# Weight sums and scale on ScalarE, second normalisation on GpSimd, weight blocks loaded and turned earlier

### What does this kernel compute?

```python
def bit_quant(W):
    scale = clip(mean(abs(W), axis=-1, keepdims=True), 1e-05, None)
    return clip(round(W / scale), -1.0, 1.0) * scale

x = x + xattn(layernorm(x), ctx, ctx)
h = layernorm(x) * ln_gamma + ln_beta
shared = silu(h @ bit_quant(shared_w1).T) @ bit_quant(shared_w2).T
probs = softmax(h @ router_w.T)
e = argmax(probs)
routed = silu(h @ bit_quant(expert_w1[e]).T) @ bit_quant(expert_w2[e]).T
out = x + shared + max(probs) * routed
```

### What does the change do?

The sums of the absolute weights come from ScalarE, as accumulated outputs of three absolute-value activations in place of one. VectorE compares each weight block in one operation for w2 and leaves signs; ScalarE multiplies them by their scale. The variance term and the second normalisation move from VectorE to GpSimd, which does the normalisation right after the reciprocal root, ahead of the scatter. The weight blocks 1 to 8 are handled in turns 1, 3, ..., 15, and the blocks 2 to 8 are loaded in turns 0, 2, ..., 12. Context lines that are far from an edit are left out.

```diff
         w_sign = sb("w_sign", [P, 2, 2, FE], BF16)
-        w_sum = sb("w_sum", [P, 2, 4])
-        w2_sum = sb("w2_sum", [P, 2])
+        w_sum = sb("w_sum", [P, 2, 3])
         s2 = sb("s2", [P, 2])
         w1_rows = sb("w1_rows", [P, 2, FE], BF16)
-        w2_over = sb("w2_over", [P, 2, FE])
+        w2_signs = sb("w2_signs", [P, 2, FE], BF16)
         w2_rows = sb("w2_rows", [P, 2, FE])
...
         w_rows_done = sem("w_rows_done")
+        w2_scaled = sem("w2_scaled")
         w_turned = sem("w_turned")
...
         LATE = NCH + 2
-        LATER = {2 * e + 1: e for e in range(1, BLOCKS - 1)}
+        LATER = {2 * e - 1: e for e in range(1, BLOCKS)}
...
                     load_c(3 + k // 2)
-                if k in (2, 4, 6, 8, 10, 12):
-                    load_ffn_weights(1 + k // 2)
-                if k == 13:
-                    load_ffn_weights(BLOCKS - 1)
+                if k % 2 == 0 and k < 2 * BLOCKS - 4:
+                    load_ffn_weights(2 + k // 2)
...
+                pool.wait_ge(st2_chain, c * 4 + 4)
+                nc.gpsimd.tensor_scalar(w2var[:, :], mv2[:, :, 1], 1.0 + LN_EPS, LN_EPS * LN_EPS, ALU.mult, ALU.add).then_inc(stats2_done, 1)
                 pool.wait_ge(stats2_done, c + 1)
...
                 nc.gpsimd.tensor_tensor(rstd2[:, :], w2var[:, :], minus_half[:, :], ALU.pow).then_inc(rstd2_done, 1)
+
+            def normalise2(c, r):
+
+                pool.wait_ge(rstd2_done, c + 1)
+                for i in range(2):
+                    nc.gpsimd.tensor_scalar(rows[:, r, i, 0:D], rows[:, r, i, D:2 * D], mv2[:, i, 0:1], rstd2[:, i:i + 1],
+                                            ALU.subtract, ALU.mult).then_inc(n2_done, 1)
...
                 pool.wait_ge(row_done, c + 1)
+                pool.wait_ge(n2_done, (c + 1) * 2)
                 pool.wait_ge(token_done, c + 1)
...
                     scale2(c - 1, k - 1)
+                    normalise2(c - 1, 1 - r)
                 if has(k - 2):
...
                 pe.wait_ge(w_rows_done, e + 1)
+                pe.wait_ge(w2_scaled, e + 1)
                 for n in range(2):
...
                     last.then_inc(counts_done, 1)
-                    pe.wait_ge(attn_done, NT)
-                    turn_weights(BLOCKS - 1, AV)
                     return
...
-            def abs_and_sign(e):
-
+            def abs_and_sums(e):
+
+                j = e % 2
                 act.wait_ge(ffn_w_loaded[e], 16)
...
                     act.wait_ge(w_rows_done, e - 1)
-                fn(w_abs[:, e % 2].rearrange("p a b -> p (a b)"), w_in[:, e].rearrange("p a b -> p (a b)"), ACT.Abs, scale=2.0)
+                for n, (m, a, b) in enumerate(((0, 0, P), (0, P, FE), (1, 0, FE))):
+                    fn(w_abs[:, j, m, a:b], w_in[:, e, m, a:b], ACT.Abs, scale=2.0, accum_out=w_sum[:, j, n:n + 1])
+
+            def signs(e):
+
                 fn(w_sign[:, e % 2].rearrange("p a b -> p (a b)"), w_in[:, e].rearrange("p a b -> p (a b)"), ACT.Sign).then_inc(w_abs_done, 1)
+
+            def scale_w2(e):
+
+                j = e % 2
+                act.wait_ge(w_rows_done, e + 1)
+                if e >= 2:
+                    act.wait_ge(w_turned, e - 1)
+                fn(w2_rows[:, j, :], w2_signs[:, j, :], ACT.Copy, scale=s2[:, j:j + 1]).then_inc(w2_scaled, 1)
...
             keep_xT(1, 1, 1)
-            abs_and_sign(0)
+            abs_and_sums(0)
+            signs(0)
             q_hi(1, 1, 1)
...
             normalise(3, 1, 3)
+            scale_w2(0)
             keep_weights(0, ST[0])
...
                     keep_xT(c + 3, 1 - r, k + 3)
+                if k in LATER:
+                    scale_w2(LATER[k])
                 if has(k + 1):
...
                     fn(expo[:], shifted[:], ACT.Exp).then_inc(expo_done, 1)
-                if k == NCH + 1:
-                    keep_weights(BLOCKS - 1, AV)
                 if has(k):
...
                     keep_weights(LATER[k], AV)
-                if k + 2 in LATER:
-                    abs_and_sign(LATER[k + 2])
-                if k == NCH - 1:
-                    abs_and_sign(BLOCKS - 1)
+                if k + 1 in LATER:
+                    abs_and_sums(LATER[k + 1])
+                    signs(LATER[k + 1])
                 if has(k):
...
                 if k >= 1:
-                    dve.wait_ge(rstd2_done, c)
+                    dve.wait_ge(n2_done, c * 2)
                 for i in range(2):
...
                     v.bn_aggr(mv2[:, i, :], stats2[:, i, :]).then_inc(st2_chain, 1)
-
-            def variance2(c):
-                dve.wait_ge(st2_chain, c * 4 + 4)
-                v.tensor_scalar(w2var[:, :], mv2[:, :, 1], 1.0 + LN_EPS, LN_EPS * LN_EPS, ALU.mult, ALU.add).then_inc(stats2_done, 1)
-
-
-
-            def normalise2(c, r):
-
-                dve.wait_ge(rstd2_done, c + 1)
-                for i in range(2):
-                    v.tensor_scalar(rows[:, r, i, 0:D], rows[:, r, i, D:2 * D], mv2[:, i, 0:1], rstd2[:, i:i + 1],
-                                    ALU.subtract, ALU.mult).then_inc(n2_done, 1)
...
-            def quantise1(e):
+            def quantise(e):
...
                     dve.wait_ge(w_turned, e - 1)
-                v.tensor_reduce(w_sum[:, j, :], w_abs[:, j].rearrange("p l (c f) -> p (l c) f", f=P), X, ALU.add).then_inc(chain, 1)
-                dve.wait_ge(chain, n[0] + 1)
-                v.tensor_scalar(s1[:, 2 * e:2 * e + 2], w_sum[:, j, 0:2], 0.5 / D, 1e-5, ALU.mult, ALU.max).then_inc(chain, 1)
-                dve.wait_ge(chain, n[0] + 2)
+                v.tensor_scalar(s1[:, 2 * e:2 * e + 2], w_sum[:, j, 0:2], 0.5 / D, 1e-5, ALU.mult, ALU.max)
+                v.tensor_scalar(s2[:, j:j + 1], w_sum[:, j, 2:3], 0.5 / FE, 1e-5, ALU.mult, ALU.max).then_inc(chain, 1)
+                n[0] += 1
+                dve.wait_ge(chain, n[0])
                 for c in range(2):
...
                                            w_sign[:, j, 0, c * P:(c + 1) * P], ALU.is_gt, ALU.mult)
-                n[0] += 2
-
-            def quantise2(e):
-
-                j = e % 2
-                v.tensor_tensor(w2_sum[:, j:j + 1], w_sum[:, j, 2:3], w_sum[:, j, 3:4], ALU.add).then_inc(chain, 1)
-                dve.wait_ge(chain, n[0] + 1)
-                v.tensor_scalar(s2[:, j:j + 1], w2_sum[:, j:j + 1], 0.5 / FE, 1e-5, ALU.mult, ALU.max).then_inc(chain, 1)
-                dve.wait_ge(chain, n[0] + 2)
-                v.tensor_scalar(w2_over[:, j, :], w_abs[:, j, 1, :], s2[:, j:j + 1], s2[:, j:j + 1], ALU.is_gt, ALU.mult).then_inc(chain, 1)
-                dve.wait_ge(chain, n[0] + 3)
-                v.tensor_tensor(w2_rows[:, j, :], w2_over[:, j, :], w_sign[:, j, 1, :], ALU.mult).then_inc(w_rows_done, 1)
-                n[0] += 3
+                v.scalar_tensor_tensor(w2_signs[:, j, :], w_abs[:, j, 1, :], s2[:, j:j + 1], w_sign[:, j, 1, :],
+                                       ALU.is_gt, ALU.mult).then_inc(w_rows_done, 1)
...
             q_lo(2, 0)
-            quantise1(0)
-            quantise2(0)
+            quantise(0)
             for half in range(2):
...
                 if k == NCH:
-                    normalise2(c - 2, r)
                     denominators(c * 2 - 1)
...
                     aggregate2(c - 1, k - 1)
-                    variance2(c - 1)
                     gate_sum(c - 2)
...
                 if k == NCH + 1:
-                    normalise2(c - 2, r)
-                    quantise1(BLOCKS - 1)
-                    quantise2(BLOCKS - 1)
                     pick_top(c - 2)
...
                     x_moments(c + 4, r, k + 4)
-                if has(k - 2):
-                    normalise2(c - 2, r)
                 if has(k + 4):
...
                     aggregate2(c - 1, k - 1)
-                    variance2(c - 1)
-                if k + 2 in LATER:
-                    quantise1(LATER[k + 2])
                 if k + 1 in LATER:
-                    quantise2(LATER[k + 1])
+                    quantise(LATER[k + 1])
```

### What does the profiler show before the change?

How to read it: one execution, slowest core, us unless ns; L and a number is a source line. 1 busy time by engine, 2 the same in 40 slices (tenths; PEclk the granted TensorE clock), 3 DMA queues, 4 the chain that set the end, 5 groups by cost and what they waited for, 6 DMA issues and landing times.

```text
span 275.9 us, 9971 instructions
## 1 busy us (share of the span) xinstructions
PE 228.1 (83%) x3342; PEld 194.4 (70%) x3342; DVE 200.2 (73%) x782; ACT 168.7 (61%) x428; POOL 124.8 (45%) x205
## 2 busy tenths in 40 slices
PE   8457999999999999999999988643069999999930
PEld 5235778778888877878878767532049999999930
DVE  5685779989998999998988789538723665576530
ACT  2534687787777787686784764512246787788710
POOL 6481202445535534553542445244201676666771
PEclk9955999999999999999999999955556999999995
DMA  6569776776676667555756710011322444444100
GB/s 185 156 144 281 182 218 155 194 215 193 153 182 194 170 143 225 149 133 150 183 109 156 201 42 22 23 39 42 114 79 57 122 135 126 129 136 133 48 37 0
DMA packets 66561, 36.93 MB, mean 134 GB/s; under 512 B 37438, under 2 KB 60098, under 8 KB 66512
## 3 DMA queue, kind: packets, MB, share of 16 engines
q1 hardware_dynamic: 63728, 29.94, 43.1%
q0 software_dynamic: 2784, 6.37, 6.4%
HBM read 20.47 MB, written 16.27 MB: 133 GB/s over the span
## 4 chain that ended last, share of the span: by engine, by line
PE 33%; DVE 14%; DMA 10%; issue 8%; ACT 4%; POOL 4%; POOLq 1%; SPq 1%; DVEq 0%; ACTq 0%
PE bank L892 9%; DMA rows_by_expert<-rows,dest 6%; PE bank L671 4%; DVE negmax L1157 3%; PE bank L874 3%; PE bank L879 3%; DMA in_rows<-rows_by_expert 2%; PE bank L634 2%; POOL out L585 2%; PE bank L613 2%; PE bank L608 2%; DVE rows L1177 2%; PE bank L864 2%; PE bank L702 1%; ACT e_t L978 1%
## 5 line engine op out<-in xcount | busy, mean ns | idle before, releaser
L585 POOL DMA_INDIRECT out<-o_rows,o_idx x39 | 38.3, 983 | 36.4 <-DVE o_idx L1471 26.0
L978 ACT ACTIVATE e_t<-bank,lne 128x512 f32<-128x512 f32 x64 | 42.2, 687 | 8.2 <-PE bank L658 8.0
L1157 DVE TENSOR_REDUCE negmax<-bank 128x8 bf16<-128x512 f32 x64 | 41.5, 680 | 1.6 <-PE bank L634 1.2
L558 POOL DMA_INDIRECT rows_by_expert<-rows,dest x32 | 32.1, 1005 | 21.2 <-POOL rows L546 12.9
L892 PE MATMUL bank<-t,g 128*128 128x128 f32 (+1 forms) x312 | 40.7, 286 | 0.0
L671 PE MATMUL bank<-v_t,e_t 128*64 128x18 f32 x1024 | 35.3, 212 | 6.0 <-ACT e_t L978 5.7
L671 PEld LDWEIGHTS bank<-v_t,e_t 128*64 128x64 f32 x1024 | 32.7, 138 | 8.2 <-issue 5.5
L892 PEld LDWEIGHTS bank<-t,g 128*128 128x128 f32 x312 | 38.0, 199 | 0.0
L654 PE MATMUL bank<-negmaxT,sel 128*128 128x128 bf16 x256 | 34.6, 221 | 0.0
L658 PE MATMUL bank<-q_t,k_t 128*128 128x64 f16 x512 | 34.6, 193 | 0.0
L658 PEld LDWEIGHTS bank<-q_t,k_t 128*128 128x128 f16 x512 | 31.4, 99 | 2.0 <-issue 0.3
(11 more groups left out here) (163 smaller groups left out, 540.4 us busy)
## 6 DMA issues: line engine op xcount, KB each, us to landing
qk_terms<-qk_hl SPq DMA_DIRECT2D x64, 128.0 KB, 2.4
in_rows<-rows_by_expert SPq DMA_DIRECT2D x39, 130.0 KB
q_t<-qk_terms SPq DMA_DIRECT2D x16, 256.0 KB
k_t<-qk_terms SPq DMA_DIRECT2D x64, 64.0 KB
w_in<-in_ffn SPq DMA_DIRECT2D x9, 256.0 KB, 3.6
rows_by_expert<-zeros SPq DMA_DIRECT2D x8, 130.0 KB, 2.5
x_all<-in_x SPq DMA_DIRECT2D x4, 256.0 KB, 4.1
c_t<-in_ctx SPq DMA_DIRECT2D x4, 256.0 KB, 3.8
```

The costliest lines, as they stand in the source:

```text
L558: nc.gpsimd.indirect_dma_start(by_expert, bass.IndirectOffsetOnAxis(ap=dest[:, r, i:i + 1], axis=0), rows[:, r, i, :], None).then_inc(scat ...
L585: nc.gpsimd.indirect_dma_start(out, bass.IndirectOffsetOnAxis(ap=o_idx[:, r, i:i + 1], axis=0), o_rows[:, r, i, :], None, bounds_check=TOK ...
L978: fn(e_t[:, i, hh].rearrange("p a b c -> p (a b c)"), ST[hh][:, :], ACT.Exp, bias=lne_col, scale=SCALE).then_inc(e_done[hh], 1)
L1157: v.tensor_reduce(negmax[:, i, 8 * hh:8 * hh + 8], A[hh][:, :].rearrange("p (a b) -> p a b", b=S), X, ALU.max, negate=True).then_inc(max_d ...
```

### How long did it take before?

| what | value |
|---|---|
| median of 3 runs | 275.53 us (274.49 to 276.35) |
| the profiled execution's own time | 277.68 us |
| its span in the profile | 275.9 us |
| PE (TensorE) busy | 228.1 us, 83% |
| DVE (VectorE) busy | 200.2 us, 73% |
| ACT (ScalarE) busy | 168.7 us, 61% |
| POOL (GpSimd) busy | 124.8 us, 45% |

### What happened to the run time?

Slower: a run takes 3.4% more time than it did.

The changed kernel is slower: its median is 287.02 us (282.66 to 291.32, 10 runs) against 275.57 us (274.49 to 276.87, 10 runs), a ratio of 1.034 with a 95% interval of 1.029 to 1.039. The profiled execution took 286.53 us and its span is 284.8 us, 8.9 us more than the span before.

The account below looks back on a forecast made before the run. With TensorE and VectorE both nearly full, relieving VectorE could return only TensorE's idle time, some 4 us. Terms: -3 loop, -0.5 drain, -0.1 last turn, +0.5 GpSimd, sum -3.1 us, giving 272.4 us, range 268.5 to 276.5.

Parts of the forecast that it names:

- GpSimd gains about 1.2 us per turn on 48% busy: In the loop, GpSimd takes about 1.2 us more work per turn, estimated from its other operations; no time cost there.
- I expect 3 us from the loop: In the loop, relieving VectorE saves 3 us, two thirds of TensorE's idle time of some 4 us.
- The argument that VectorE can give back no more than TensorE's idle time: In steady turns, relieving VectorE returns at most TensorE's idle time, 0.5 to 1.1 us in 20, some 4 us overall.
- The drain, forecast 0.5 us shorter: As the loop drains, the normalisation no longer queues on VectorE, saving 0.5 us.
- Taking the quantisation out of VectorE's last turn: In the last turn 2.5 us leaves VectorE's chain, but routing's matmul ended only 0.1 us earlier, so 0.1 us saved.
- GpSimd's passes were forecast to add 0.5 us there: In the last turn, GpSimd's two normalisations take perhaps 0.5 us longer.
- The rival named for "slower": GpSimd's 1 us normalisations delay scatter and VectorE's residual, slowing VectorE: 0.3 us per turn, tail 1 us, 279 us; chance 0.12.

### Why was the prediction wrong?

It forecast 272.4 us, and the kernel took 287.02, the wrong way and outside the range.

**The main cause is the second normalisation on GpSimd.** With it and its variance back on VectorE, and all the rest of the change kept, the time was 0.992 of that before (0.986 to 0.998; the medians of all runs are equal, 276.55 us); with it alone moved, in the kernel before, 1.043 (1.038 to 1.047). The whole change measured 1.034.

**How it costs.** GpSimd works through one list in order, and the two passes hold it for 1.57 us per turn, ahead of the scatter and of the factor with which ScalarE normalises a later chunk. That factor's start slips from 4.0 to 5.9 us after the start of rstd, the reciprocal root. Seven steady turns, all at the full clock, took 68.5 us with the normalisation on VectorE and 71.3 in the changed kernel. With two passes of the same form on GpSimd whose results nobody reads, and the real normalisation on VectorE, they took 70.4; letting TensorE wait for those passes too added nothing (70.5). So of these 2.7 us the held list has 1.9 and the late result 0.1; the cause of the rest is open. With only one of the two passes on GpSimd the same turns took 68.8 us and the drain 26.6, where the kernel before has 69.5 and 26.6: the list had room for 0.8 us per turn and not for 1.6. Which item behind the passes matters was not isolated. The chain of waits points at the factor, then ScalarE's list, then the exponentials, and ScalarE's wait for the factor stands in the traces of all five kernels measured with two passes on GpSimd, and of none of the other three. In the drain, three turns in which little other work overlaps, it was 25.9 us with the normalisation on VectorE, 28.2 with the spare passes, 30.9 with TensorE's wait as well, 31.0 in the changed kernel; the mean clock there was 0.90, 0.86, 0.75 and 0.69, so part of these steps is the clock.

**The step that failed: "GpSimd gains about 1.2 us per turn on 48% busy".** The sum gave this work no cost in the loop, because GpSimd was idle for half of it. The size was too small, 1.8 us per turn (9.6 to 13.3 us of each 20), but the error was to take idle time for slack. The idle time stood in the wrong places. In the steady stretch from 84 to 160 us GpSimd had waited 14.6 us for VectorE's moments, ahead of rstd, and 17.2 us ahead of the count updates, late in its list. The added 14.0 us of work did fit into the latter (17.2 fell to 3.1 us), but the scatter and the factor stand between the passes and that wait, and nothing took up the delay of those.

**"I expect 3 us from the loop" also failed, for VectorE.** The 3 us were two thirds of TensorE's idle time in the loop. With the weights' work off it and the normalisation kept, VectorE's busy time in eight steady turns fell by 3.9 us, from 70.7 to 66.8, and the turns themselves by 0.65 us, from 78.90 to 78.25. Over the loop from the first chunk's rstd to the last's it was 0.9 us (144.7 to 143.8), where loop and drain were forecast to give 3.5. The argument that VectorE can give back no more than TensorE's idle time was right as a bound; two thirds of it was a guess. VectorE's freed time became waits for other engines. Its waits between 84 and 160 us (engine line waited for: us, times, longest), first of the kernel before, then of the one with the normalisation kept:

```profile
DVE rows L1177 <- DMA rows_by_expert<-rows,dest: 1.2, 2, 0.9
DVE top L1212 <- PE bank L702: 1.2, 4, 0.3
DVE qk_hl L1145 <- ACT qk_hl L949: 0.7, 1, 0.7
DVE negmax L1157 <- PE bank L634: 0.4, 1, 0.4
```

```profile
DVE top L1223 <- PE bank L700: 2.2, 7, 0.3
DVE rows L1215 <- POOL rstd L526: 1.7, 3, 0.8
DVE qk_hl L1156 <- ACT qk_hl L959: 1.0, 3, 0.6
DVE negmax L1168 <- PE bank L632: 1.0, 1, 1.0
DVE rows L1188 <- DMA rows_by_expert<-rows,dest: 0.5, 1, 0.5
```

**The drain, forecast 0.5 us shorter, got 4.4 us longer.** The forecast had the normalisation no longer queue on VectorE. But VectorE did its two passes in 0.60 us straight after rstd there, and GpSimd needs 1.58. TensorE's clock also took part. In the changed kernel it fell to half, 1.2 GHz, at about 175 us, some 19 us before rstd of the last chunk (194.2); before the change it fell at about 180 us, 6 us before that rstd (186.4). In the 5 us ahead of the fall TensorE had been busy for 3.3 us. How much of the drain's 4.4 us is the clock and how much the waits that precede it was not separated.

**The last turn: right for the weights, too small for GpSimd.** Taking the quantisation out of VectorE's last turn was forecast to give 0.1 us; from rstd to the router's maximum it went from 3.89 to 3.82 us with the normalisation on VectorE. GpSimd's passes were forecast to add 0.5 us there; they added 1.0 (4.86 us).

**The rival named for "slower" had the right suspect and the wrong path.** It had GpSimd's passes at 1 us each (0.79 measured) and VectorE's residual waiting for the scatter. That wait did not grow: 1.2 us before and 0.6 after, between 84 and 160 us. At 279 us it was also too cheap: it left out the delay of ScalarE's factor and the clock.

### What carries over to other kernels?

The idle share of an engine is no measure of what can be added to it; look where in its in-order list the idle time stands, what will stand behind the new work, and who waits for that. Moving work off a nearly full engine is worth only what the fullest of the others can use, here 0.65 us of time for 3.9 us of work in eight turns, while the engine that takes it may be the slower one at it. Try the parts of such a change one by one: here the weights' part alone cost nothing and may have gained 0.8%, under a loss of 4.3% from the other part.

### What did the runs show of the hardware that was not expected?

- An accumulated output on ScalarE comes as an extra instruction of 188 ns for each activation that asks for it, here three for each weight block, 4.0 us over 21 of them between 40 and 190 us.
- A pass on GpSimd took longer beside more work on VectorE. The pass over 128x128 took 790 ns in the changed kernel, 831 ns when the weights' work was also on VectorE, and 875 ns as a spare pass beside VectorE's own normalisation, whose mean was 342 ns without the spare passes and 355 ns with them (all between 40 and 190 us). The Trainium skill's "GPSIMD Engine Reference", section "Specifications", says that GpSimd shares its SBUF interfaces with VectorE, with contention when VectorE runs an instruction in a 2-port mode or with two SBUF inputs; the numbers go the same way, but other differences between the passes (their scalars and their output tile) were not excluded.
- TensorE's clock can fall inside a loop that keeps it over 90% busy: in the changed kernel once, for 3.4 us, after TensorE had been busy for 1.2 of 2 us, in a turn that then took 12.0 us instead of 9.7. The runs of the changed kernel spread from 282.66 us at a mean granted clock of 0.909 to 291.32 us at 0.876.
- In three of the six experiments, those in which both GpSimd and VectorE have a pass behind the second rstd, GpSimd stood idle for 3.6 to 3.9 us ahead of its second scatter without a wait that the profile shows; in the other five kernels this gap was 1.1 us. The early turns of the three took 45.3 to 46.5 us, those of the others 39.2 to 41.6. In each of the three the clock fell for about 7 us after the gap, and the cause of the gap is open.
